# Down products on tiles of 128 tokens instead of pairs of 112

## The chip, the cores and the metric

One core of one Trainium2 chip. The metric is the device time of one execution in microseconds (us); smaller is better. The kernel before takes 450.74 us, the median of three runs (450.72 to 452.32).

The engines by the names that the profile uses: PE is TensorE's matmuls, PEld its loads of weights, DVE is VectorE, ACT ScalarE, POOL GpSimd, and SP is the SyncE engine, which only issues transfers here. A DMA is a transfer; "landing" is the time from its issue until its data has arrived and its semaphore says so.

## The reference, cut to what matters

A gated cross-attention block and a feed-forward block over 1792 tokens (32 batches of 56) of 512 features. The change lies in the second half:

```python
h = layernorm(x1)                                  # x1 = x + tanh(g) * attention(...)
pre = einsum('bsd,edf->ebsf', h, w1) + b1          # three experts, 512 x 512
act = stack([tanh(pre[0]), gelu(pre[1]), silu(pre[2])])
expert_out = einsum('ebsf,efd->ebsd', act, w2) + b2
# top 2 of 3 experts by a router's score; the coefficients are per token
moe = sum over the two ranks of top_val * expert_out[j]
out = x1 + tanh(g_ffn) * moe
```

The product with `w2` is "down", the one with `w1` is "up". In the kernel the coefficient of an expert that is not chosen is zero, so all three experts are computed and summed.

## The kernel before

The tokens go in eight duos of 224, a duo being two halves `u` of 112 (two batches each). One turn D of a software pipeline works on three duos at once: attention scores and output of duo D ("this"), context keys, normalised rows and queries of duo D + 1 ("next"), and the feed-forward part of duo D - 1 ("prev"). There are a lead, turns 0 ("first") to 7 ("last"), and a tail, turn 8, that only has "prev". Turn 1 ("second") also splits the last third of W1 and all of W2 into two float16 parts.

Each engine has one function `body(turn)` with its own order, written out by hand. Order on TensorE in a middle turn: `ctxT` (transposes of the context), scores `S0`, `S1`, transposes `hT0`, `hT1` of `h`, scores `S2`, `S3`, keys and values `KV`, `gate`, `up0`, `up1`, `PT0`, `PT1` (transposes of the softmax), `up2`, `PT2`, `PT3`, `up3`, `O0`, `O1`, `xT`, `vnorm`, `up4`, `up5`, queries `Q0`, `Q1`, then `dn0`, `rank`, `dn1`, `dn2`, `dn3`, `W0`, `W1` (the attention's output product), `dn4`, `dn5`. Turn 7 has `dn3` behind `W1`, and its `dn5` stands in the tail behind `hT`.

Every matrix operand is split into a high and a low float16 part, so a product of four blocks of 128 is 12 matmuls (`split_chain`, lines 1507 to 1509: high x high, high x low, low x high). `dn{2e+u}` multiplies the activations of expert e and half u, 112 tokens, with W2 of that expert: 112 tokens as weights of the array, 512 columns moving.

What surrounds it, by lines of the profile:

- ScalarE takes `up` from PSUM (L734) and writes the high half of the activations `act` with `round_act` (L741), two blocks at a time; VectorE writes the low half with `split_act` (L1139). `act_ready` counts these.
- `combine` (L1119 to L1124, VectorE) makes `coef` and then `coef_down`, the coefficients per token and expert; after `coef` it signals `coef_ready`. It first waits until the previous `y` is stored.
- `bias_sum(u)` (L635, L641, GpSimd): three multiplications of `b2` by `coef` and two additions, for half u. Order on GpSimd: the four `probs` scalings (L648), `bias_sum(0)`, the reciprocal roots `ln_r` of the second layernorm for both halves (L667 to L672), `bias_sum(1)`, `finish(0)`, `finish(1)` (L625: adds the bias to `y` and signals `y_ready`).
- `down(i)` (L1103, VectorE) adds PSUM times `coef_down` to `y`, for the first expert to `x1`. Order on VectorE at the end of a turn: `combine`, `split_output` (`OT`, L1177, which `W0` needs), `split_act(4)`, `split_act(5)`, `down(0)` to `down(2)`, for each half `x1` from `W0`, `W1` (L1434) with its statistics (L947, L950), `down(3)` to `down(5)`, then the next turn's scores (L1074, L1077).
- ScalarE makes `h` from `x1` and `ln_r` (L913), then `h_abs` (L920), and in the next turn `ctxT` (L774) and `hT` (L820), whose low half is VectorE's L1208.
- SP issues, in a turn: `xr` (L460), the context two duos ahead (L452), `x_sb` (L464), 16 small transfers `VB` (L482), and at the end one store of `y` (L510), for which it waits on `y_ready`.
- In the tail the bias of half 1 is VectorE's (`bias_rows`, L1109), and GpSimd adds `x1` to the bias of half 0 (`add_rows`, L629), which `down(0)` then takes.

Eight PSUM banks are handed out by the list `PLAN`; `in_turn` and `Turn.before` count the uses of a bank so that waits are constants. There is a second path ("general") for masks that need more than one window of keys; it is not run with these inputs.

Of the kernel before, what the change touches and what calls it, by code (L numbers as in the profile page):

```python
# [17 lines left out]
ALU = mybir.AluOpType  # L18
# [44 lines left out]
def flamingo_block(nc, x, ctx_rows, mask, g_attn, g_ffn, wq, wk, wv, wo, gate_w, gate_r, gate_b, w1, b1, w2, b2, out):  # L63
# [23 lines left out]
    def in_turn(turn, bank, before=None):  # L87

        n = 0
        for item, b, kind in (LEAD_PLAN if turn == "lead" else PLAN):  # L90
            if item == before:
                break
            n += b == bank and present(kind, turn)
        return n

    class Turn:
# [5 lines left out]

        def before(self, item, bank=None):

            bank = BANK[item] if item else bank
            at = in_turn(self.kind, bank, item) if item else 0
            if self.kind == "lead":
                return at
            at += in_turn("lead", bank)
            if self.kind == "first":  # L110
                return at
            at += in_turn("first", bank)
            if self.kind == "mid":
                return (self.D - 1) * in_turn("mid", bank) + at
            at += (DUOS - 2) * in_turn("mid", bank)
            if self.kind == "last":
                return at
            return at + in_turn("last", bank)

    def all_turns(body):  # L120

        body(Turn("lead", -1))
        body(Turn("first", 0))
        for D in range(1, DUOS - 1):
            body(Turn("mid", D, second=D == 1))
        body(Turn("last", DUOS - 1))
        body(Turn("tail", DUOS))

    def all_turns_general(eng, body):

        body(Turn("lead", -1, general=True))
        body(Turn("first", 0, general=True))
        body(Turn("mid", 1, second=True, general=True))
        with eng.Fori(2, DUOS - 1) as D:
            body(Turn("mid", D, general=True))
        body(Turn("last", DUOS - 1, general=True))
        body(Turn("tail", DUOS, general=True))
# [6 lines left out]
    out_v = out.rearrange("(n u p) d -> n p u d", u=2, p=U)  # L144
    ctx_v = ctx_rows.rearrange("(n b) k d -> n b k d", b=NB)

    with ExitStack() as stack:
# [19 lines left out]
        b2_sb = sb("b2_sb", [U, NE, DM])  # L167
# [90 lines left out]
        act = sb("act", [P, 2, NE, KC, 2 * U], F16)  # L258
# [11 lines left out]
        coef = sb("coef", [U, 2, NE])  # L270
        coef_down = sb("coef_down", [U, 2, NE])
        b2_part = sb("b2_part", [U, 2, DM])
        b2_sum = sb("b2_sum", [U, 2, DM])
        y = sb("y", [U, 2, DM])
# [90 lines left out]
        bias_step = sem("bias_step")  # L365
        y_ready = sem("y_ready")
# [64 lines left out]
        def _(sp):  # L431
# [22 lines left out]
            def body(turn, ahead=True):  # L454
# [31 lines left out]
                if turn.kind == "lead":  # L486
                    sp.wait_ge(consts_ready, 1)
                    spread_context_values()
                    sp.dma_start(b2_sb[:].rearrange("p e d -> p (e d)"), b2.broadcast_to([U, NE * DM])).then_inc(b2_loaded, 16)
# [12 lines left out]
                if turn.prev:  # L502
                    if turn.kind == "tail":
                        for u in range(2):
                            sp.wait_ge(y_ready, 2 * (D - 1) + u + 1)
                            sp.dma_start(out_v[D - 1, :, u, :], y[:, u, :]).then_inc(y_stored, 16)
                        return
# [4 lines left out]
            sp.sem_inc(y_stored, 1)  # L512
# [5 lines left out]
            with sp.If(one_window > 0):  # L518
                body(Turn("lead", -1))
                body(Turn("first", 0))  # L520
                for D in range(1, DUOS - 1):
                    body(Turn("mid", D), ahead=D < DUOS - 2)
                body(Turn("last", DUOS - 1), ahead=False)
                body(Turn("tail", DUOS), ahead=False)
            with sp.Else():
                body(Turn("lead", -1, general=True))
                body(Turn("first", 0, general=True))
                with sp.Fori(1, DUOS - 2) as D:
                    body(Turn("mid", D, general=True))
                body(Turn("mid", DUOS - 2, general=True), ahead=False)  # L530
                body(Turn("last", DUOS - 1, general=True), ahead=False)
                body(Turn("tail", DUOS, general=True), ahead=False)
            sp.wait_ge(y_stored, 16 * (DUOS + 1) + 1)
# [3 lines left out]
        def _(pool):  # L537
# [80 lines left out]

            def body(turn):
                D = turn.D  # L620

                def finish(u):

                    taken(pool, turn, f"dn{2 * (NE - 1) + u}")
                    g.tensor_tensor(y[:, u, :], y[:, u, :], b2_sum[:, u, :], ALU.add).then_inc(y_ready, 1)  # L625

                def add_rows(u):

                    g.tensor_tensor(b2_sum[:, u, :], b2_sum[:, u, :], x1[:, u, :], ALU.add).then_inc(rows_added, 1)  # L629

                def bias_sum(u):

                    for e in range(NE):
                        n = 10 * (D - 1) + 5 * u + 2 * e
                        g.tensor_tensor((b2_part if e else b2_sum)[:, u, :], b2_sb[:, e, :],  # L635
                                        coef[:, u, e:e + 1].broadcast_to([U, DM]), ALU.mult).then_inc(b2_step, 1)
                        if e == 0:
# [1250 lines left out]
```

## Time and profile before

| | us |
|---|---|
| median of three runs (lowest, highest) | 450.74 (450.72, 452.32) |
| the profiled execution | 450.33 |
| its span, first to last instruction | 448.6 |
| PE busy in the span | 422.0 (94%) |
| PEld, DVE, ACT, POOL busy | 342.4, 316.8, 229.5, 190.4 |
| turns 2 to 6, each | 50.9 |

The profile is one execution. Matmuls are pipelined: the time of a single one overlaps that of the next, so a stretch of them is read from starts, not from the sum of durations. Instructions that wait are not shown as busy; the idle time before one and what ended it stand in brackets. Turn D begins with its `ctxT`: turn 1 at 58.5, turn 2 at 112.27, turn 5 at 265.07, turn 6 at 316.00; turn 7 has none and begins at 366.9.

### The profile page before, as it was taken

How to read it: one execution, taken by the hardware profiler on the slowest of the kernel's cores; microseconds unless marked ns; L12 is line 12 of the kernel's file. 1: busy time of each engine (PE TensorE's matmuls, PEld its weight loads, DVE VectorE, ACT ScalarE, POOL GpSimd, SP SyncE). 2: the span in 40 equal slices, each digit the busy share in tenths (PEclk: the TensorE clock that was granted, in tenths of full speed). 3: DMA queues.
4: the chain of work that ended last, by engine and by line, in shares of the span. 5: the costliest groups of instructions: out<-in, count | busy, mean ns of one | idle time of the engine just before them, and what ended most of it. 6: DMA issues, size and time to landing. Idle time of an engine off the chain costs nothing.

```text
span 448.6 us, 9499 instructions
## 1 busy us (share of the span) xinstructions
PE 422.0 (94%) x3565; PEld 342.4 (76%) x3565; DVE 316.8 (71%) x812; ACT 229.5 (51%) x454; POOL 190.4 (42%) x276
## 2 busy tenths in 40 slices
PE   1696999999999999999999999999999998999995
PEld 1685798865998679966999679976899668866963
DVE  4668978799848669484757669485767569495692
ACT  3556668961696046831586045930586136713620
POOL 7424205007740576043650576133750566058250
PEclk9999999999999999999999999999999999999999
DMA  8889020100130004100221003100110002000101
GB/s 279 280 289 277 9 65 2 46 2 1 51 99 6 1 1 107 47 2 1 62 55 39 1 1 107 45 5 0 45 40 7 1 1 83 1 0 1 43 1 47
DMA packets 19676, 24.19 MB, mean 54 GB/s; under 512 B 12120, under 2 KB 12344, under 8 KB 19112
## 3 DMA queue, kind: packets, MB, share of 16 engines
q1 hardware_dynamic: 19192, 17.22, 14.2%
q10 hardware_dynamic: 432, 6.30, 3.7%
q8 instruction: 31, 0.51, 0.5%
q14 instruction: 21, 0.17, 0.1%
HBM read 19.31 MB, written 3.67 MB: 51 GB/s over the span
## 4 chain that ended last, share of the span: by engine, by line
PE 82%; DVE 10%; ACT 4%; issue 2%; DMA 1%; POOL 1%; DVEq 0%; ACTq 0%
PE bank L1507 21%; PE bank L1509 21%; PE bank L1508 21%; PE bank L1518 4%; PE bank L1486 3%; DVE w_slots L971 2%; PE bank L1551 2%; PE bank L1537 2%; PE bank L1557 1%; PE bank L1501 1%; DVE probs L1077 1%; DVE top L1074 1%; PE bank L1495 1%; DMA x_sb<-x 1%; ACT w_slots L704 1%
## 5 line engine op out<-in xcount | busy, mean ns | idle before, releaser
L1507 PE MATMUL bank<-hT,w_slots 128*128 128x224 f16 x384 | 99.4, 259 | 0.0
L1509 PE MATMUL bank<-hT,w_slots 128*128 128x224 f16 x384 | 99.4, 259 | 0.0
L1508 PE MATMUL bank<-hT,w_slots 128*128 128x224 f16 x384 | 99.4, 259 | 0.0
L1507 PE MATMUL bank<-w_slots,act 128*112 128x512 f16 x192 | 72.9, 380 | 0.0
L1508 PE MATMUL bank<-w_slots,act 128*112 128x512 f16 x192 | 72.8, 379 | 0.0
L1509 PE MATMUL bank<-w_slots,act 128*112 128x512 f16 x192 | 72.8, 379 | 0.0
L635 POOL TENSOR_TENSOR b_sum<-b_sb,coef 112x512 f32<-112x512 f32 x15 | 15.6, 1039 | 122.2 <-DVE coef L1122 122.2
L913 ACT ACTIVATE h<-x,ln_r 112x512 f32<-112x512 f32 x16 | 13.0, 813 | 100.6 <-POOL ln_r L672 100.6
L648 POOL TENSOR_TENSOR probs<-probs,sum_rec 112x512 f32<-112x512 f32 x31 | 32.0, 1063 | 38.6 <-DVE sum_rec L1088 38.6
L641 POOL TENSOR_TENSOR b_sum<-b_sum,b_part 112x512 f32<-112x512 f32 x30 | 40.1, 1338 | 2.4
L1507 PEld LDWEIGHTS bank<-hT,w_slots 128*128 128x128 f16 x384 | 38.7, 101 | 0.3 <-issue 0.3
L734 ACT ACTIVATE act_t<-bank,b_sb,un_up 128x224 f32<-128x224 f32 x64 | 31.0, 536 | 15.5 <-PE bank L1509 15.4
L1508 PEld LDWEIGHTS bank<-hT,w_slots 128*128 128x128 f16 x384 | 37.5, 98 | 0.0
L1509 PEld LDWEIGHTS bank<-w_slots,act 128*112 128x112 f16 x192 | 25.0, 130 | 16.5
L1509 PEld LDWEIGHTS bank<-hT,w_slots 128*128 128x128 f16 x384 | 37.5, 98 | 0.0
L1103 DVE SCALAR_TENSOR_TENSOR y<-bank,coef_down,y 112x512 f32<-112x512 f32 x32 | 23.8, 747 | 18.6 <-PE bank L1509 18.1
L1507 PEld LDWEIGHTS bank<-w_slots,act 128*112 128x112 f16 x192 | 25.0, 130 | 15.1
L1508 PEld LDWEIGHTS bank<-w_slots,act 128*112 128x112 f16 x192 | 25.0, 130 | 15.1
L635 POOL TENSOR_TENSOR b_part<-b_sb,coef 112x512 f32<-112x512 f32 x30 | 33.7, 1122 | 2.4
L1509 PE MATMUL bank<-xnT,w_slots 128*128 128x224 f16 x128 | 33.1, 259 | 0.0
L1507 PE MATMUL bank<-xnT,w_slots 128*128 128x224 f16 x128 | 33.1, 259 | 0.0
L1508 PE MATMUL bank<-xnT,w_slots 128*128 128x224 f16 x128 | 33.1, 259 | 0.0
(227 smaller groups left out, 982.6 us busy)
## 6 DMA issues: line engine op xcount, KB each, us to landing
w_slots<-w ACTq DMA_DIRECT2D x2, 3072.0 KB, 11.5
x_sb<-x SPq DMA_DIRECT2D x8, 448.0 KB, 3.7
xr<-x SPq DMA_DIRECT2D x8, 448.0 KB, 5.5
out<-y SPq DMA_DIRECT2D x7, 448.0 KB, 3.3
ctx_sb<-ctx_rows SPq DMA_DIRECT2D x32, 64.0 KB, 3.7
VB<-v_sb SPq DMA_DIRECT2D x128, 4.0 KB, 1.8
w_slots<-wq SPq DMA_DIRECT2D x1, 1024.0 KB, 6.3
w_slots<-wo SPq DMA_DIRECT2D x1, 1024.0 KB, 8.8
```

What stands on the lines that cost most here:

```text
L635: g.tensor_tensor((b2_part if e else b2_sum)[:, u, :], b2_sb[:, e, :], coef[:, u, e:e + 1].broadcast_to([U, DM]), ALU.mult).then_inc(b2_st ...
L641: g.tensor_tensor(b2_sum[:, u, :], b2_sum[:, u, :], b2_part[:, u, :], ALU.add).then_inc(b2_step, 1)
L648: g.tensor_tensor(probs[:, b], probs[:, b], sum_rec[:, b, :].unsqueeze(2).broadcast_to([U, HP * J * S, WIN]), ALU.mult).then_inc(probs_sca ...
L734: ins = a.activation(act_t[:, i % 4, m, :], bank[BANK[f"up{i}"]][:, m * 2 * U:(m + 1) * 2 * U], func, bias=bias[:, k:k + 1], scale=unscale)
L913: a.activation(h[:, u, :], x1[:, u, :], ACT.Identity, bias=ln2_r[:, u, 2:3], scale=ln2_r[:, u, 1:2]).then_inc(h_ready, 1)
L971: v.scalar_tensor_tensor(w_split[:, c, 1, :], w_slots[:, c + AHEAD, :], scale_of(c), w_split[:, c, 0, :], ALU.mult, ALU.subtract).then_inc ...
L1103: v.scalar_tensor_tensor(y[:, u, :], bank[BANK[f"dn{i}"]][0:U, :], coef_down[:, u, e:e + 1], rows[:, u, :], ALU.mult, ALU.add).then_inc(y_ ...
L1486: last = t.transpose(dst[:, k * rows:(k + 1) * rows], src[:, k * P:(k + 1) * P], ident[0:rows, 0:rows])
L1507: t.matmul(dst, left(0), right(0), start=i == 0, stop=False)
L1508: t.matmul(dst, left(0), right(1), start=False, stop=False)
L1509: last = t.matmul(dst, left(1), right(0), start=False, stop=i == len(pairs) - 1)
L1518: t.matmul(dst[j][0:U, c:c + P], QT[own(j), b, 2 * hp:2 * hp + 2, :].rearrange("p c q -> p (c q)"), KB[own(j), b], start=True, stop=False)
```

## The change

The down products no longer go by halves of 112 tokens but by tiles of 128 tokens counted over all 1792, which are 14. The tokens that are finished with duo D - 1 close one, two, two, two, one, two, two and two tiles in turns 1 to 8; with one tile, `dn1`, `dn3` and `dn5` are left out on every engine. What follows from that:

- `act` becomes a ring of 384 tokens. `round_act` and `split_act` write a duo's 224 tokens into it, in two pieces where the ring wraps (duos 1, 3, 5 and 6).
- The rows of a tile come from two halves, which lie on other partitions. SP moves the rows of `x1` to `tile_rows` (four tiles) and the coefficients to `tile_coefs` with transfers inside the chip, three or four of each per duo. `coef` and `coef_down` lie side by side, and `coef_ready` is signalled after `coef_down`.
- `down`, `finish`, `add_rows`, `bias_sum` and `bias_rows` work on 128 rows of a tile; `bias_sum(1)` and `finish(1)` go where there is one tile. `y` is gone, the sums build up in `tile_rows`, and a store is one tile.
- New waits: GpSimd's `bias_sum(0)` and VectorE's `down(0)` on the moved coefficients, `down(0)` and `x1` on the moved rows, SP on earlier stores before it moves rows into a slot. The wait on `y_stored` in `combine` goes.
- `b2_part` and `b2_sum` move into weight slots that are free by then, `b2` is loaded to 128 rows, and the general path is written out without loops.

```diff
+            absent = item in ("dn1", "dn3", "dn5") and len(turn.tiles) < 2
+    FIRST_TILE = [U * 2 * D // P for D in range(DUOS + 1)]
+    def tiles_of(D):
+        return list(range(FIRST_TILE[D], FIRST_TILE[D + 1]))
+    def pieces_of(D):
+        for u in range(2):
+            t0 = (2 * D + u) * U
+            for k in range(t0 // P, (t0 + U - 1) // P + 1):
+                a, b = max(t0, k * P), min(t0 + U, (k + 1) * P)
+                yield k, slice(a - k * P, b - k * P), u, slice(a - t0, b - t0)
+    def ring_parts(D):
+        at, n = 2 * U * D % RING, 2 * U
+        first = min(n, RING - at)
+        return [(slice(at, at + first), slice(0, first))] + ([(slice(0, n - first), slice(first, n))] if first < n else [])
+    ACT_TILES, ROW_TILES = 3, 4
+    RING = ACT_TILES * P
...
@@ SP, body(turn)
-                    sp.wait_ge(y_ready, 2 * D)
-                    carried(sp)
-                    sp.dma_start(out_v[D - 1], y[:]).then_inc(y_stored, 16)
+                    sp.wait_ge(coef_ready, D)
+                    for k, p, u, r in pieces_of(D - 1):
+                        sp.dma_start(tile_coefs[p, k % ROW_TILES, :], coefs[r, u, :]).then_inc(coefs_moved, 16)
+                def move_rows(wanted, stored):
+                    moved = [piece for piece in pieces_of(D) if (piece[0] < FIRST_TILE[D + 1]) == wanted]
+                    if moved and moved[-1][0] >= ROW_TILES:
+                        sp.wait_ge(y_stored, 16 * stored)
+                    for k, p, u, r in moved:
+                        sp.dma_start(tile_rows[p, k % ROW_TILES, :], x1[r, u, :]).then_inc(rows_moved, 16)
+                if turn.this:
+                    sp.wait_ge(ln2_stats, 2 * D + 2)
+                    move_rows(True, FIRST_TILE[D - 1] if D else 0)
+                for k in turn.tiles:
+                    sp.wait_ge(y_ready, k + 1)
+                    sp.dma_start(out_v[k], tile_rows[:, k % ROW_TILES, :]).then_inc(y_stored, 16)
+                if turn.this:
+                    move_rows(False, FIRST_TILE[D])
@@ GpSimd, body(turn)
-                    pool.wait_ge(coef_ready, D)
+                    pool.wait_ge(coefs_moved, 16 * pieces_before(D))
                     bias_sum(0)
...
-                    bias_sum(1)
-                    finish(0)
-                    finish(1)
+                    if len(turn.tiles) > 1:
+                        bias_sum(1)
+                    for u in range(len(turn.tiles)):
+                        finish(u)
@@ ScalarE, round_act
-                    a.activation(act[:, 0, e, 2 * half:2 * half + 2, :].rearrange("p m t -> p (m t)"),
...
+                    for at, part in ring_parts(D - 1):
+                        last = a.activation(act[:, 0, e, 2 * half:2 * half + 2, at], src[:, :, part], ACT.Copy,
+                                            scale=scale[:, N_ACT + e:N_ACT + e + 1])
@@ VectorE, down, combine, split_act, x1
+                    if u >= len(turn.tiles):
+                        return
+                        dve.wait_ge(coefs_moved, 16 * pieces_before(turn.D))
+                        dve.wait_ge(rows_moved, 16 * pieces_before(turn.D))
-                    v.scalar_tensor_tensor(y[:, u, :], bank[BANK[f"dn{i}"]][0:U, :], coef_down[:, u, e:e + 1],
-                                           rows[:, u, :], ALU.mult, ALU.add).then_inc(y_ready if ended else free, 1)
+                    v.scalar_tensor_tensor(row, bank[BANK[f"dn{i}"]][:], tile_coefs[:, slot, NE + e:NE + e + 1],
+                                           added, ALU.mult, ALU.add).then_inc(y_ready if ended else free, 1)
...
-                    dve.wait_ge(y_stored, 16 * (D - 1) + 1)
+                    if D > 1:
+                        dve.wait_ge(coefs_moved, 16 * pieces_before(D - 1))
...
+                    if D:
+                        dve.wait_ge(rows_moved, 16 * pieces_before(D))
@@ TensorE, do_down
+                    if u >= len(turn.tiles):
+                        return
+                    at = turn.tiles[u] % ACT_TILES * P
-                    done(f"dn{i}", split_chain(dst[0:U, :], [(lambda s, k=k: act[:, s, e, k, u * U:(u + 1) * U],
+                    done(f"dn{i}", split_chain(dst[:], [(lambda s, k=k: act[:, s, e, k, at:at + P],
```

## Rows read from the trace of the kernel before

**Rows 1.** Stages: start:end, length, busy us of PE, PEld, DVE, ACT, POOL; clock, DMA share, GB/s.

```profile
58.50:112.30 53.80, 51.59 (x430) 41.53 (x431) 45.06 (x108) 35.21 (x68) 16.27 (x25) 1.00 0.06 16
...
265.07:316.00 50.93, 50.93 (x430) 41.39 (x429) 34.83 (x89) 25.68 (x52) 22.80 (x31) 1.00 0.14 35
```

**Rows 2.** TensorE by time (start, length, what): `dn4`, `ctxT`, `hT`, `PT` around turn 6's start.

```profile
310.66 0.38 PE L1507 MATMUL bank<-w_slots,act 128*112 128x512 f16 x1
...
315.84 0.60 PE L1486 MATMUL bank<-ident,ctx_sb 128*128 128x128 f32 x4
...
317.79 0.99 PE L1486 MATMUL bank<-ident,h 112*128 112x112 f32 x8
...
327.80 0.94 PE L1537 MATMUL bank<-ident,probs 112*128 112x112 f32 x8
```

**Rows 3.** Costliest groups: one of the three lines of down products, loads of weights.

```profile
L1507 PEld LDWEIGHTS bank<-w_slots,act 128*112 128x112 f16 x192 | 25.0, 130 | 15.1
```

**Rows 4.** VectorE by time: `x1` of turn 5, with the idle time before it.

```profile
308.34 0.75 DVE L1434 SCALAR_TENSOR_TENSOR x<-bank,un_on,xr 112x512 f32<-112x512 f32 x1 [3.80 <-PE bank L1509]
```

**Rows 5.** SP's issues by time, turn 5 and the seam to turn 6.

```profile
285.18 10.90 SPq L482 DMA_DIRECT2D VB<-v_sb  x16
...
323.01 0.39 SPq L460 DMA_DIRECT2D xr<-x  x1
```

**Rows 6.** DMA issues: operation, count, KB each, median us to landing.

```profile
x_sb<-x SPq DMA_DIRECT2D x8, 448.0 KB, 3.7
...
VB<-v_sb SPq DMA_DIRECT2D x128, 4.0 KB, 1.8
```

**Rows 7.** GpSimd by time: first and last of `bias_sum(0)`, `ln_r`, `probs`.

```profile
298.32 1.04 POOL L635 TENSOR_TENSOR b_sum<-b_sb,coef 112x512 f32<-112x512 f32 x1 [15.95 <-DVE coef L1122]
...
303.54 1.27 POOL L641 TENSOR_TENSOR b_sum<-b_sum,b_part 112x512 f32<-112x512 f32 x1
310.29 0.19 POOL L667 TENSOR_TENSOR ln_r<-ln_mv,eps_col 112x1 f32<-112x1 f32 x1 [5.48 <-DVE ln_mv L950]
...
325.97 4.07 POOL L648 TENSOR_TENSOR probs<-probs,sum_rec 112x512 f32<-112x512 f32 x4 [3.52 <-DVE sum_rec L1088]
```

**Rows 8.** ScalarE by time: `h`, `h_abs`, `ctxT`, `hT` at the same seam.

```profile
311.54 0.81 ACT L913 ACTIVATE h<-x,ln_r 112x512 f32<-112x512 f32 x1 [13.28 <-POOL ln_r L672]
...
314.71 0.61 ACT L920 ACTIVATE h_abs<-h 112x512 bf16<-112x512 f32 x1
...
316.47 0.60 ACT L774 ACTIVATE ctxT_sb<-bank 128x512 f32<-128x512 f32 x1 [0.44 <-PE bank L1486]
318.43 0.98 ACT L820 ACTIVATE hT<-bank 128x448 f16<-128x448 f32 x2 [1.36 <-PE bank L1486]
```

**Rows 9.** Turn 1 by time: VectorE, VectorE, TensorE, ScalarE.

```profile
93.33 1.27 DVE L1139 SCALAR_TENSOR_TENSOR act<-act_t,scale,act 128x448 f16<-128x448 f32 x2
...
100.57 0.17 DVE L1124 TENSOR_TENSOR coef_down<-coef,un_down 112x6 f32<-112x6 f32 x1
...
101.73 0.39 PE L1507 MATMUL bank<-w_slots,OT 128*112 128x512 f16 x1 [0.74 <-DVE OT L1177]
...
114.69 0.98 ACT L820 ACTIVATE hT<-bank 128x448 f16<-128x448 f32 x2 [0.52 <-PE bank L1486]
```

**Rows 10.** Last turn and tail by time: GpSimd, VectorE, GpSimd, VectorE.

```profile
404.30 0.19 POOL L667 TENSOR_TENSOR ln_r<-ln_mv,eps_col 112x1 f32<-112x1 f32 x1 [1.59 <-DVE ln_mv L950]
...
413.35 0.75 DVE L1103 SCALAR_TENSOR_TENSOR y<-bank,coef_down,y 112x512 f32<-112x512 f32 x1 [1.32 <-PE bank L1509]
...
431.36 1.53 POOL L629 TENSOR_TENSOR b_sum<-b_sum,x 112x512 f32<-112x512 f32 x1
...
441.52 0.75 DVE L1103 SCALAR_TENSOR_TENSOR y<-bank,coef_down,y 112x512 f32<-112x512 f32 x1 [1.84 <-PE bank L1509]
```

**Rows 11.** TensorE by time: the first Gram matmuls of the lead.

```profile
10.11 1.89 PE L1495 MATMUL bank<-w_slots 128*128 128x128 bf16 x16
```

**Rows 12.** Stage behind the last matmul (columns as in rows 1; the third number from the end is the clock).

```profile
446.00:448.60 2.60, 0.00 (x0) 0.00 (x0) 0.00 (x0) 0.00 (x0) 0.00 (x0) 0.92 0.21 68
```

More of the change, by code:

```diff
@@ L89, in in_turn, with pieces_before @@
         n = 0
-        for item, b, kind in (LEAD_PLAN if turn == "lead" else PLAN):
+        for item, b, kind in (LEAD_PLAN if turn.kind == "lead" else PLAN):
             if item == before:
                 break
-            n += b == bank and present(kind, turn)
-        return n
+            absent = item in ("dn1", "dn3", "dn5") and len(turn.tiles) < 2
+            n += b == bank and present(kind, turn.kind) and not absent
+        return n
+    TILES = TOK // P
+    FIRST_TILE = [U * 2 * D // P for D in range(DUOS + 1)]
[7 more added lines that the diff above has]
+                yield k, slice(a - k * P, b - k * P), u, slice(a - t0, b - t0)
+    def pieces_before(D):
+        return sum(1 for d in range(D) for _ in pieces_of(d))
+    def ring_parts(D):
[4 more added lines that the diff above has]
+    RING = ACT_TILES * P
     class Turn:
@@ L101, in __init__, with turn_of, all_turns @@
             self.this, self.next, self.prev = (present(k, kind) for k in ("this", "next", "prev"))
+            self.tiles = tiles_of(D - 1) if self.prev else []
         def before(self, item, bank=None):
             bank = BANK[item] if item else bank
[L106 to L137, printed above, removed]
+            at = in_turn(self, bank, item) if item else 0
+            for D in range(-1, self.D):
+                at += in_turn(turn_of(D), bank)
+            return at
+    def turn_of(D, general=False):
+        kind = {-1: "lead", 0: "first", DUOS - 1: "last", DUOS: "tail"}.get(D, "mid")
+        return Turn(kind, D, second=D == 1, general=general)
+    def all_turns(body, general=False):
+        for D in range(-1, DUOS + 1):
+            body(turn_of(D, general))
     WINDOWS = KEYS // WIN
@@ L269, in flamingo_block @@
         coef2 = sb("coef2", [U, 2, 2, NE])
[L270 to L274, printed above, removed]
+        coefs = sb("coefs", [U, 2, 2 * NE])
+        coef, coef_down = coefs[:, :, 0:NE], coefs[:, :, NE:2 * NE]
+        tile_coefs = sb("tile_coefs", [P, ROW_TILES, 2 * NE])
+        tile_rows = sb("tile_rows", [P, ROW_TILES, DM])
+        b2_part = w_slots[:, CHUNKS:CHUNKS + 2, :]
+        b2_sum = w_slots[:, CHUNKS + 2:CHUNKS + 4, :]
         g_ctx = sb("g_ctx", [P, DM])
@@ L518, in _ @@
             with sp.If(one_window > 0):
[L519 to L524, printed above, removed]
-            with sp.Else():
[L526 to L533, printed above, removed]
+                for D in range(-1, DUOS + 1):
+                    body(turn_of(D), ahead=D < DUOS - 2)
+            with sp.Else():
+                for D in range(-1, DUOS + 1):
+                    body(turn_of(D, general=True), ahead=D < DUOS - 2)
+            sp.wait_ge(y_stored, 16 * TILES)
         @block.gpsimd
```

87 lines of the change are left out of this document (47 added, 40 removed).

## The prediction

> **What bounds the kernel now.** I read the stages first. Turn 5 stands for turns 2 to 6, which agree within 0.01 us: TensorE is busy for the whole 50.93 us, every other engine for 35 us or less. Turn 1 is longer, 53.8 us, and TensorE idles 2.2 of them [rows 1]. So a matmul that goes from a full turn is time, until something that was hidden comes late. What could come late is read at the seam of two turns: the chain from the router's coefficients over GpSimd's `bias_sum(0)` to `ln_r`, `h`, the transposes `hT`, and on to the next turn's scores and `probs`.
>
> **The matmuls.** A down product is 12 matmuls. In turn 5 `dn4` begins at 310.66 and the transposes behind `dn5` at 315.84 [rows 2]: 5.18 us for 24, 0.216 us each, 2.59 us a product. Before there are 3 x 192 = 576 of them [rows 3], after 42 products of 12 = 504. The 72 that go are 15.5 us, 7.8 in each of the two turns with one tile, 1 and 5 (224 D / 128 rounded down gives 1, 3, 5, 7, 8, 10, 12, 14 finished tiles). A product that stays moves the same 512 columns. Its weights are 128 rows instead of 112; their load takes 130 ns and lies under the 216 of the matmul before [rows 3], and would at 200.
>
> **Turn 5 on TensorE.** In the coordinates of the old trace, without `dn1` and `dn3` everything from `W0` on comes 5.18 us earlier: `dn4` at 305.48, and then, without `dn5`, the context's transposes at 308.07. Context and first scores take 1.95 us (315.84 to 317.79), so the transposes of `h` could begin at 310.0 instead of 317.79 [rows 2].
>
> **What is late there.** Coefficients now reach GpSimd and VectorE through SP. `coef_ready` comes with `coef_down`, one instruction and 0.2 us later, at 298.44 [rows 7, 9]; then SP issues three small transfers for duo 4. SP is free: its 16 `VB` transfers are issued by 296.08 [rows 5]. The trace has no transfer of 24 bytes a row. The nearest is `VB`, 4 KB in small pieces, 1.8 us to land; the far end is `x_sb`, 448 KB, 3.7 us [rows 6]. I take 1.8, and 0.45 us from issue to issue, between the 0.39 of `xr` and the 0.68 of `VB` [rows 5]: 298.44 + 0.1 + 2 x 0.45 + 1.8 = 301.24, 2.9 us after the old start of `bias_sum(0)`. That sum took 6.5 us, 298.32 to 304.81; at its shortest instructions (three of 1.04, two of 1.27, gaps of 0.08) it is 6.0 [rows 7]. VectorE's `act` halves, which ran beside it, are over by then, so I take 6.3.
>
> It ends at 307.5. Before, GpSimd then waited 5.48 us for the first `ln_r`; now it runs straight into both, 1.25 us each (310.29 to `h` at 311.54): 310.0 [rows 7, 8]. VectorE is not the limit: `x1` follows `W1` at 305.7 and its statistics are done by 307.6. The second `h` starts at 310.0; ScalarE has 0.75 us of it and 1.9 of `h_abs` and `ctxT` before the copy of `hT` (314.71 to 318.43 less two waits), so 312.7 against 318.43 [rows 8]. VectorE's low halves, scores and sums follow in one piece, and so does GpSimd's `probs`; its second block ended at 328.0, and TensorE took it at 328.2, in the middle of the eight transposes from 327.80 [rows 2, 7]: 0.2 us of slack. **Turn 5 gives 5.7 + 0.2 = 5.9 us of 7.8.** Bounds: 4.0 with 3.7 us of landing, 7.8 if the chain is no limit.
>
> **Turn 1.** VectorE is the limit here: it still splits the weights W2, and TensorE waits for `OT` until 101.73 [rows 9]. Without `dn1` and `dn3` it only waits longer, so 5.2 us are gone at once. `dn5` leaves 2.6. `coef_ready` at 100.74 gives landed coefficients at 103.5, the sum to 109.8, `ln_r` to 112.3, and the copy of `hT` at 115.0, 0.3 us later than the old 114.69 [rows 9]; with the slack of 0.2 I charge 0.1, bounds -2 and +2.6.
>
> **Turns with two tiles, 2, 3, 4 and 6.** The same delay, with up to four transfers: the sum ends near 308, and `ln_r` is wanted at 310.29 [rows 7]. Free: 2.4 us in GpSimd's wait, 1.36 more in ScalarE's before `hT` [rows 8]. VectorE's `down(0)` now waits for both transfers; behind it are `down(1)`, `down(2)` and `x1`, and VectorE sat 3.8 us before `x1` [rows 4]. Where the ring wraps (turns 2, 4, 6, 7) six `round_act` and six `split_act` become two instructions each. I price one more instruction at 0.2 us (VectorE's smallest here takes 0.17 [rows 9]), 1.2 us a turn on each of two engines that idle 16 and 25 us of it [rows 1]; without that cover it would be 1.2 us in each of the four turns.
>
> **SP.** Past `VB` nothing else waits behind the coefficients. At the seam the rows of `x1` (448 KB a duo), two stores instead of one and a wait for those stores come before `xr` and the context. SP issued `xr` at 323.01, and `W0` of that turn is over 30 us away [rows 5]: 5 us later still costs nothing. The rows are wanted a turn after they start, so `down(0)`'s wait for them is free.
>
> **Last turn and tail.** In turn 7 GpSimd waits 1.59 us before `ln_r`; with the sum 3.2 us later `h` comes 1.6 later, and so do the low halves of `hT`. Before, they ended 1.32 us ahead of `dn5`, behind which the gate's matmuls stand, and ScalarE held idle time between its copies; about 0 to 0.3 is lost [rows 10]. In the tail `add_rows` (431.36 to 432.9) ends 2.8 us later, at 435.7; `down(0)`, VectorE's three `bias_rows` and `down(1)` to `down(3)` take 0.75 us apiece, to 441.0, and `down(4)` is wanted at 441.52 [rows 10]. Free by 0.5. I charge 0.1 for both.
>
> **Sum.** 5.9 - 0.1 - 0.1 = 5.7 us. The profiled execution took 450.33 us (span 448.6 and 1.73 around it): 444.6. The median of the three runs lies 0.41 above it, so I forecast **445.0**.
>
> **Rivals.**
> - *The chain does not bind* (quicker landing, shorter sum): turn 5 gives 7.8 and turn 1 2.6, 440.3 us. For it: it takes 1.8 us less on the chain, and SP and the sum are the parts that no row fixes. Against: two unknown parts would both have to be short. 0.13.
> - *TensorE's clock falls in turn 1.* Without `dn1` and `dn3`, and with `dn2` waiting for `split_act(3)` until 94.6, TensorE stands from 97.4 to 101.73, 4.3 us [rows 9]. After 9 us without work in the lead, the Gram matmuls took 118 ns for 128 columns, where later 512 take 216: the lower level, 1.2 GHz, and the higher one [rows 2, 11]. At the end the granted clock of 446.0 to 448.6 averages 0.92; if it was 0.5 where it fell, it fell about 4.1 us after the last matmul [rows 12]. 4.3 us lies on that edge. `W0` and `W1` at the lower level cost 5.2 us: `W1` ends at 112.1, and `x1`, `ln_r`, `h` and `hT` follow about 2.5 us later than in the old trace: 447.4. 0.16. The Trainium skill (TensorE: Matmul & The Clock Gate, HAM oscillation) says that a long enough pause in TensorE's work brings its throttled clock back, so that the work behind it starts cold; by that rule this change would pay in turn 1, and the rows above neither show nor exclude it.
> - *The transfers land late, the gain is swallowed.* With 3.3 us to land, 1.5 more, turns 1 and 5, turn 7 and the tail lose another 1.5, 1.5, 1.3 and 1.0: 450.3. 0.12.
> - *Slower.* The same place from a landing of 4.0 us on: 2.2 + 2.2 + 2.0 + 1.7 = 8.1 us eat the 5.7 and 2.4 more. At 4.2 us it is 453.8. For it: `x_sb` is near with 3.7. Against: it is 448 KB, these are under 3, and at 298 the queue holds nothing else. 0.06.
> - *It doesn't do what it says*: matmuls on 128 rows run slower and pay for the 72. Their load would have to grow from 130 ns past 216 [rows 3]. 0.02, about 449.
>
> **How the numbers follow.** 0.51 for the forecast (443.5 to 446.5). The range 440.0 to 449.0 leaves out the slower case and most of the swallowed gain, 0.17. A measurement of this kernel can tell about 0.5% from no change, 2.25 us. Faster by more (under 448.5): 0.51 + 0.13 + 0.16, and 0.01 of the last, 0.81; within: 0.13; slower: 0.06.
>
> **What would show it.** 504 down matmuls 0.216 us apart; turn 5 near 45 us, turn 1 near 53.9, the other middle turns at 50.9; GpSimd's idle time before `ln_r` gone in turns 1 and 5, about 2.4 us in the others; coefficients landed 2.8 us after `coef_down`; in turn 1 a wait of 4.3 us before `W0`, and the pace of the matmuls behind it. I am wrong if small transfers take over 3 us, if two-tile turns leave 50.9 us, or if TensorE waits where no row here shows a wait.

## The result and the profile after

The changed kernel took 448.17 us (median of 7 runs, 445.19 to 449.42) beside 452.07 of the kernel before: a ratio of 0.992, interval 0.990 to 0.994. A second set gave 447.64 (8 runs, 444.95 to 450.91) beside 451.89: 0.992, 0.989 to 0.995. The forecast was 445.0, from 450.74 for the kernel before. Of the 5.7 us that it promised, 3.9 are there beside the 452.07 measured with the change, and 2.6 beside the 450.74 of earlier. The runs of the change lie 6 us apart; those of the kernel before lie 2 apart, at two levels, 450.5 and 452.0. The spread of the change is what had to be explained.

The profiled execution is one of the quickest, 445.19 us with a span of 443.5. Stages of the changed kernel (start:end, length, busy PE, PEld, DVE, ACT, POOL, clock, DMA share, GB/s): turns 1, 2, 5 and 6, which answer to [rows 1].

```profile
58.76:112.42 53.66, 46.56 (x393) 36.81 (x394) 41.96 (x105) 34.52 (x67) 14.45 (x23) 0.94 0.09 23
112.42:163.79 51.37, 51.08 (x429) 39.12 (x428) 34.39 (x95) 28.27 (x61) 17.77 (x28) 1.00 0.18 48
...
265.63:308.77 43.14, 43.14 (x393) 35.58 (x392) 31.41 (x86) 23.05 (x47) 18.72 (x23) 1.00 0.17 47
308.77:360.92 52.15, 50.89 (x427) 38.83 (x426) 34.37 (x95) 28.41 (x61) 19.25 (x33) 1.00 0.12 32
```

Turn 5 is 7.8 us shorter than in [rows 1]. Turn 1 has 5.0 us less TensorE work and is only 0.14 us shorter, at a mean clock of 0.94. For the comparisons below I measure from the first gate product of a turn to that of the next, which in the kernel before and in all variants is the same point of the work. Span and turns, in us, from each trace:

| | first gate product | turn 1 | 2 | 5 | 6 | last | rest | span |
|---|---|---|---|---|---|---|---|---|
| before | 64.47 | 53.81 | 50.93 | 50.93 | 49.10 | 42.03 | 35.5 | 448.6 |
| changed, profiled first | 64.70 | 53.89 | 51.38 | 43.85 | 50.18 | 42.03 | 35.6 | 443.5 |
| changed, a run of 450.99 (a2) | 66.52 | 53.65 | 51.37 | 44.70 | 50.20 | 45.51 | 35.5 | 449.3 |

Turns 3 and 4 take 50.9 in all. In the first trace of the change turns 5 and 6 together gain 6.0 us, turns 1 and 2 lose 0.5, the rest 0.4: 448.6 - 6.0 + 0.5 + 0.4 = 443.5.

The chain that holds turn 5 (start, length, engine, line, operation; in brackets the idle time before it and what ended it): coefficients, their transfers, the bias sum, `ln_r`, `h`, TensorE's transposes.

```profile
299.08 0.17 DVE L1157 TENSOR_TENSOR coefs<-coefs,un_down 112x6 f32<-112x6 f32 x1
299.27 1.86 SPq L521 DMA_DIRECT2D tile_coefs<-coefs  x3
302.39 2.16 POOL L656 TENSOR_TENSOR w_slots<-b_sb,tile_coefs 128x512 f32<-128x512 f32 x2 [19.28 <-DMA tile_coefs<-coefs]
307.09 1.27 POOL L662 TENSOR_TENSOR w_slots<-w_slots 128x512 f32<-128x512 f32 x1
308.44 0.19 POOL L689 TENSOR_TENSOR ln_r<-ln_mv,eps_col 112x1 f32<-112x1 f32 x1
310.88 0.81 ACT L938 ACTIVATE h<-x,ln_r 112x512 f32<-112x512 f32 x1 [0.36 <-POOL ln_r L694]
311.84 0.38 PE L1524 MATMUL bank<-ident,h 112*128 112x112 f32 x2 [0.51 <-ACT h L938]
```

The idle time before `ln_r` of [rows 7] is gone: from 302.39 on GpSimd runs without a stop into `ln_r`. TensorE waits 0.5 us for `h` where before it waited for nothing.

And turn 1: `W0` on TensorE by time,

```profile
101.84 0.65 PE L1545 MATMUL bank<-w_slots,OT 128*112 128x512 f16 x1 [4.11 <-DVE OT L1213]
```

and the stages where TensorE stands and after (columns as above; the third number from the end is the clock):

```profile
100.00:101.00 1.00, 0.00 (x0) 0.00 (x0) 0.93 (x5) 0.00 (x0) 0.00 (x0) 0.83 0.00 0
101.00:107.00 6.00, 5.16 (x13) 2.67 (x14) 4.11 (x8) 0.00 (x0) 2.66 (x3) 0.50 0.02 1
```

The last matmul before ended at 97.7. The clock fell 2.9 us later, in the pause, to its lower level (1.2 GHz) and stayed there to 107.5: the first 13 of the 24 matmuls of `W0` and `W1` are 0.43 us apart instead of 0.216.

### The profile page after: what moved, and what is told of

Same layout as the page of the kernel before. It is cut to its first block, busy times and chain, and to the rows that moved or that the text cites. A ratio compares the mean times of both kernels' runs of the same rounds, so it can differ in the third digit from the quotient of the medians.

```text
span 443.5 us, 9451 instructions
## 1 busy us (share of the span) xinstructions
PE 411.8 (93%) x3493; PEld 319.8 (72%) x3493; DVE 308.8 (70%) x830; ACT 232.9 (53%) x478; POOL 173.5 (39%) x264
## 4 chain that ended last, share of the span: by engine, by line
PE 71%; DVE 15%; ACT 5%; POOL 4%; issue 2%; DMA 1%; SPq 0%; DVEq 0%; ACTq 0%; POOLq 0%
PE bank L1545 19%; PE bank L1547 19%; PE bank L1546 19%; PE bank L1556 3%; DVE w_slots L996 2%; PE bank L1524 2%; PE bank L1589 2%; DVE probs L1102 2%; PE bank L1575 2%; DVE top L1099 2%; POOL probs L670 1%; DVE sums L1111 1%; PE bank L1533 1%; PE bank L1595 1%; DMA x_sb<-x 1%
## 5 line engine op out<-in xcount | busy, mean ns | idle before, releaser
L656 POOL TENSOR_TENSOR w_slots<-b_sb,tile_coefs 128x512 f32<-128x512 f32 x39 | 41.1, 1055 | 150.9 <-DMA tile_coefs<-coefs 148.8
L1545 PE MATMUL bank<-w_slots,act 128*128 128x512 f16 x168 | 63.7, 379 | 1.6 <-DVE act L1174 1.6
L1547 PE MATMUL bank<-w_slots,act 128*128 128x512 f16 x168 | 63.7, 379 | 0.0
L1546 PE MATMUL bank<-w_slots,act 128*128 128x512 f16 x168 | 63.7, 379 | 0.0
L1135 DVE SCALAR_TENSOR_TENSOR tile_rows<-bank,tile_coefs,tile_rows 128x512 f32<-128x512 f32 x40 | 29.1, 748 | 19.4 <-PE bank L1547 13.9
L662 POOL TENSOR_TENSOR w_slots<-w_slots 128x512 f32<-128x512 f32 x26 | 33.2, 1278 | 2.0
L749 ACT ACTIVATE probs<-probs 112x512 f32<-112x512 f32 x32 | 20.2, 630 | 23.4 <-DVE probs L1102 23.3
L1545 PEld LDWEIGHTS bank<-w_slots,act 128*128 128x128 f16 x168 | 16.8, 100 | 19.3 <-issue 1.6
L1547 PEld LDWEIGHTS bank<-w_slots,act 128*128 128x128 f16 x168 | 16.4, 98 | 19.8
L1545 PE MATMUL bank<-w_slots,OT 128*112 128x512 f16 x64 | 25.6, 399 | 5.0 <-DVE OT L1213 5.0
```

What stands on the lines that cost most here:

```text
L662: g.tensor_tensor(b2_sum[:, u, :], b2_sum[:, u, :], b2_part[:, u, :], ALU.add).then_inc(b2_step, 1)
L749: a.activation(at, at, ACT.Exp).then_inc(probs_ready, 1)
L1135: v.scalar_tensor_tensor(row, bank[BANK[f"dn{i}"]][:], tile_coefs[:, slot, NE + e:NE + e + 1], added, ALU.mult, ALU.add).then_inc(y_ready ...
L1545: t.matmul(dst, left(0), right(0), start=i == 0, stop=False)
L1546: t.matmul(dst, left(0), right(1), start=False, stop=False)
L1547: last = t.matmul(dst, left(1), right(0), start=False, stop=i == len(pairs) - 1)
```

## Experiments

Theory A, formed from the first trace: turn 1's pause lets TensorE's clock fall, and that takes back part of the gain and makes the runs vary. Theory B, in the expectations, is that the spread comes from elsewhere. Theory C, told below, came later, from the trace of a run of 451 us.

### The change once more (a0), and turn 1 kept busy (e1)

> The changed kernel once more, beside the three that follow. Its runs lay between 445.2 and 449.4 us, and the profiled one showed TensorE's clock at the lower level from 100.7 to 107.4 us, in turn 1, where the engine had nothing to do for 4.1 us. Theory A (the clock sets the missing 3 us): the runs spread again over some 4 us, and a profile of a slower run shows the lower level over more of W0, W1 and dn4. Theory B (the spread is elsewhere, in the lead's loads): turn 1 is 53.7 us again in the profile, and the stretch before 58.8 us differs. About 448 us in both.

Measured: 447.64 us as told above; its trace is that of the first within 0.2 us.

e1 repeats in turn 1 a product where `dn1` and `dn3` stood:

```diff
 if u >= len(turn.tiles):
+    if D == 1 and i in (1, 3):
+        at = turn.tiles[0] % ACT_TILES * P
+        split_chain(item(f"dn{i}", turn)[:], [...the product of tiles[0]...])
     return
```

> One part: in turn 1 TensorE multiplies again where dn1 and dn3 stood (24 matmuls on the one tile into banks that nobody reads), so that it does not stand idle for long before W0; everything else as in the changed kernel. Theory A (clock): the granted clock stays 1.00 through turn 1, W0 and W1 take 2.59 us each, turn 1 is 0.5 us shorter than the 53.7 of the changed profile, and the runs move together near 444.7 us, 3 us under the changed kernel's median. Theory B: the clock stays up too, but the runs spread over 4 us as before and the median gains 0.5 us or less.

Measured: 445.62 us (5 runs, 444.70 to 446.05), ratio 0.986 (0.984 to 0.989). The wait before `W0` is 0.64 us and the clock stays up in turn 1:

```profile
100.00:110.00 10.00, 9.36 (x44) 4.84 (x43) 9.08 (x19) 0.03 (x1) 4.09 (x4) 1.00 0.02 2
```

TensorE multiplies 24 times more, and the kernel is 2 us quicker. That looked like theory A, but the trace doesn't add up to it: turns 1 and 2 take 104.74 us together, against 105.27 in the first trace of the change. The clock cost 0.5 us, not 2.

### GpSimd's order (e2), and both (e3)

```diff
+late = turn.this and len(turn.tiles) == 1
-if turn.prev:
+if turn.prev and not late:
     ...bias_sum(0)
 ...ln_r of both tiles
+if late:
+    pool.wait_ge(coefs_moved, 16 * pieces_before(D))
+    bias_sum(0)
```

> One part: in turns 1 and 5 GpSimd makes the two ln_r before bias_sum(0), so that the sum and its wait for the moved coefficients no longer stand ahead of h. If the sum is what holds turn 5 at 6.0 of 7.8 us, TensorE's wait between the two transposes of h at turn 6's start (0.51 us) goes, and turns 5 and 6 together give 7.5 us or more: 1.5 us less than the changed kernel in its own profile, near 446.5 where the changed kernel is near 448. If ScalarE's chain or probs hold it, under 0.5 us. The clock still falls in turn 1.

Measured: 446.05 us (6 runs, 445.05 to 448.12), ratio 0.989 (0.986 to 0.992). Turn 5 is 43.32 and turn 1 stays 53.65, its clock fallen. Turns 5 and 6 together give 6.5 us and not the 7.5 expected: TensorE no longer waits between the two transposes of `h`, but its two waits for `probs` from GpSimd in turn 6, 0.31 and 0.43 us, stay as in the change.

> Both parts together. Without the clock's fall and without the sum ahead of h, turn 1 is bound by VectorE's OT and by W0, W1, dn4: about 1.2 us shorter than before the change; turns 5 and 6 give 7.5. Theory A: 442 us, runs within 1.5 us of each other. Theory B: about 445.5, spread over 4 us.

Measured: 442.61 us (5 runs, 441.52 to 443.09), ratio 0.980 (0.978 to 0.982): quicker than both kernels. Turns 5 and 6 give 7.4 us here, with one wait of 0.28 us for `probs` left. Turns 1 and 2 take 102.6 us against 105.0 in e2, which differs only in the 24 repeated matmuls. So the clock is worth 2.5 us in turn 1 once the chain over the coefficients is out of the way; with that chain in place it hides all but 0.5 of them.

### One turn of the two at a time (f1, f2), and two more traces (a2, b2)

f1 repeats all three products in turn 1 (the condition is `D == 1`), f2 all three in turn 5 (`D != 1`).

> The changed kernel, but in turn 1 TensorE multiplies again where dn1, dn3 and dn5 stood (the products go to banks that nobody reads), so only turn 5 saves TensorE work. Theory A (in turn 1 the saving is taken back and made to vary by TensorE's clock, turn 5 gains 6.0 us in every run): turns 1 and 2 take the 104.7 us together that they take in the kernel before (53.8 + 50.9, between the first gate products of the turns), turns 5 and 6 stay 6.0 shorter, so the span is 448.6 + 0.2 - 6.0 + 0.2 = 443.0, or 1.6 more where the clock falls in the prologue as in the trace of e1: 444.7 or 446.3 us, the median about 445.5 and all runs within 2 us. Theory B (what makes the changed kernel vary is in turn 5 or in machinery that all turns share): runs over 4 us apart as in the changed kernel, median about 447.6.

Measured: 445.80 us (4 runs, 444.95 to 446.96), ratio 0.989 (0.986 to 0.992); turn 5 43.83, turns 1 and 2 104.76.

> The changed kernel, but in turn 5 TensorE multiplies again where dn1, dn3 and dn5 stood, so only turn 1 saves TensorE work, 24 matmuls for one weight tile less of each of 3 experts. Theory A: turn 5 has its 50.9 us again, turns 1 and 2 lose 0.5 together as in the profiled run of the change, and more in other runs: 448.6 + 0.2 + 0.5 + 0.2 = 449.5 in the best run, 451.3 us, the median 453 to 454, slower than the kernel before although TensorE has 36 matmuls (7.8 us) less to do; runs 4 us apart. Theory B: within 0.3% of the kernel before (451.9), runs within 2 us.

Measured: 451.31 us (10 runs, 450.80 to 453.11), ratio 1.002 (1.000 to 1.004). Turns 1 and 2 take 105.1 us against 104.7 of the kernel before: 36 matmuls fewer, and nothing gained. `W0` waits 4.11 us here too and its stretch stands at half the clock:

```profile
102.00:108.00 6.00, 4.52 (x11) 2.43 (x12) 4.68 (x12) 0.00 (x0) 2.08 (x2) 0.50 0.02 1
```

Its runs lie 2.3 us apart, as those of the kernel before, though turn 1 is that of the change. The record has each run's mean granted clock: here the six runs at 0.991 or more lie from 450.80 to 451.38 us, the four at 0.988 from 452.62 to 453.11. Theory A expected 453 to 454 and 4 us: as the reason for the spread of the change it falls. The whole gain comes from turn 5.

> The changed kernel once more, for a second trace of it. Theory A: where the time is above 446 us the trace shows further stretches at TensorE's lower level beside that of 100.8 to 107.4 us, in the prologue (1.6 us, as in e1) or in turn 1, and turns 5 and 6 are as before (43.8 and 50.2 us). Theory B: turns other than 0 to 2 are longer, at the full clock.

Measured: 450.99 us; its row stands in the table above. Against the first trace it loses 1.8 us ahead of turn 1, 0.85 in turn 5 and 3.5 in the last turn, and turn 1 is no longer. The prologue is theory A's (23.5 to 26.9 us at half the clock). Turn 5 is not: it runs at the full clock. Its GpSimd waits for the coefficients (first row), and so it does in the last turn (second row), where TensorE then waits for `h` (third and fourth):

```profile
304.83 2.16 POOL L656 TENSOR_TENSOR w_slots<-b_sb,tile_coefs 128x512 f32<-128x512 f32 x2 [20.16 <-DMA tile_coefs<-coefs]
...
399.65 1.04 POOL L656 TENSOR_TENSOR w_slots<-b_sb,tile_coefs 128x512 f32<-128x512 f32 x1 [19.80 <-DMA tile_coefs<-coefs]
407.92 0.29 PE L1524 MATMUL bank<-ident,h 112*128 112x112 f32 x1 [1.52 <-ACT h L938]
409.10 0.90 PE L1524 MATMUL bank<-ident,h 112*128 112x112 f32 x4 [0.61 <-ACT h L938]
```

and there its clock falls, as the stage of these 4 us shows:

```profile
409.00:413.00 4.00, 3.90 (x13) 1.89 (x14) 1.16 (x2) 2.04 (x6) 3.69 (x5) 0.57 0.00 2
```

From the first issue on SP to GpSimd's first instruction it is 3.99 us in turn 5 (304.83 - 300.84) instead of 3.12, and 5.50 in the last turn (399.65 - 394.15) instead of 3.64. The DMA view of that last stretch, 393.5 to 400.5, shows what else moved (queues: packets, MB, share; then issues: count, KB, us to landing):

```profile
q8 instruction: 1, 0.02, 0.8%
tile_coefs<-coefs SPq DMA_DIRECT2D x1, 1.5 KB, 1.7
tile_coefs<-coefs SPq DMA_DIRECT2D x1, 1.1 KB, 1.8
tile_coefs<-coefs SPq DMA_DIRECT2D x1, 1.9 KB, 1.8
tile_coefs<-coefs SPq DMA_DIRECT2D x1, 0.8 KB, 3.6
```

One block of instructions (q8, one packet) comes in while the coefficients are under way, and the transfer of 0.8 KB lands after 3.6 us. **Theory C**: such a fetch, crossing the coefficients in turn 5 or the last turn, is what parts the runs. Over the twelve traces of the changed kernel and its variants there are 96 sets of these transfers, eight to a trace. In 16 of them the slowest transfer lands after 2.2 to 3.6 us, and in each of the 16 a q8 packet starts while the set is under way, between 0.1 us ahead of the first issue and 3.4 us behind it. In the other 80 the slowest lands after 1.8 to 1.9 us, and no q8 packet starts between the first issue and the last landing (one starts 0.15 us ahead of a first issue; that set has the 1.9). In the two traces at 445.2 us the fetch of turn 5 comes 4.1 us after the first issue, when the last of its three transfers had landed, in a2 1.8 us after it. Between two q8 packets TensorE executes some 254 matmuls and loads of weights in the mean, so the fetches are read as TensorE's own.

The trace of e2 (446.04 us) has a second late set in the last turn, where e2 keeps the change's order:

```profile
396.21 2.16 POOL L656 TENSOR_TENSOR w_slots<-b_sb,tile_coefs 128x512 f32<-128x512 f32 x2 [19.25 <-DMA tile_coefs<-coefs]
404.50 0.57 PE L1528 MATMUL bank<-ident,h 112*128 112x112 f32 x4 [0.81 <-ACT h L942]
```

A fetch crosses it, and GpSimd starts 4.56 us after the first issue (396.21 - 391.65) instead of 3.64, 0.92 late. That turn takes 43.43 us instead of 42.03. Some 0.5 of the 1.4 us belongs to another fall of the clock, at the turn's start (g1 below has it alone); what is left is the 0.9 of the late coefficients.

> The kernel before once more, for a second trace of it: its runs lie at 450.5 and at 452.0 us. If the clock in the prologue parts them, a run at 452.0 shows some 4 us at the lower level between 20 and 30 us, the first gate products 1.5 us later than the 64.5 of the first trace, and all turns from there as long as in the first trace (53.8, 50.9 x4, 49.1, 42.0).

Measured: 450.74 us, at the lower of the two levels: first gate product at 64.94, turns as in the first trace, no stretch at half the clock ahead of the end. The upper level was not met in a trace. Six traces of the changed kernel and its variants show some 3.4 us at half the clock between 22.9 and 28 us and the first gate product at 66.1 to 66.5, 1.6 us late, which is the step between the two levels; for the kernel before it is argued, not shown. In the sets of a0, f1 and g1 all runs of the kernel before above 451.5 us have a mean granted clock of 0.995 or 0.996, but so have some at the lower level.

### The fetches moved (g1), the coefficients made late (g2), the wait taken away (i1)

```diff
 do_keys_values()
+for _ in range(24):
+    t.matmul(item("vnorm")[:, 0:1], ...half_ident..., row_any_bf[:], start=True, stop=True)
 do_norms("norms_o", N_O, N_W1, 2)
```

> The changed kernel with 24 one-column matmuls more on TensorE, in its pause of 2 us in the prologue (20.2 to 22.5 us), into a bank that nobody reads: as many instructions as e1 adds in turn 1, so that every later block of TensorE's instructions is fetched that much earlier against the work, and the work of turns 1 to 7 itself is as in the change. Theory C (what makes the changed kernel vary is a 16 KB instruction fetch that in some runs crosses the coefficients' transfers in turn 5 or the last turn; the trace at 451.0 us has one in each and coefficients 0.9 and 1.9 us late, the traces at 445.2 us have none): the fetches lie as in e1, before the coefficients, turn 5 stays at 43.8 and the last at 42.0 in all runs; runs 445.0 to 447.0 (the clock in the prologue, 1.6 us), median about 446, while the clock still falls in turn 1. Theory A (TensorE's pause in turn 1 makes the runs vary): as the changed kernel, 445 to 451 us, median 447.6. The matmuls themselves cost at most 0.2 us.

Measured: 445.72 us (6 runs, 444.69 to 447.21), ratio 0.988 (0.986 to 0.991). The fetch of turn 5 now lies between 298 and 299 us, ahead of the coefficients' first issue at 300.85, and the coefficients of turn 5 and the last turn land in 1.7 to 1.8 us. The DMA view of 298 to 299 us, and that of 300.5 to 304.5:

```profile
q8 instruction: 1, 0.02, 8.7%
...
tile_coefs<-coefs SPq DMA_DIRECT2D x1, 2.6 KB, 1.8
tile_coefs<-coefs SPq DMA_DIRECT2D x1, 0.4 KB, 1.7
tile_coefs<-coefs SPq DMA_DIRECT2D x1, 2.2 KB, 1.8
```

Turn 1 is 54.07 with its clock fallen, and even the prologue's fall is there in the trace, of the slowest run. The last turn takes 42.49 us, not 42.0: the clock falls at its start, from 368.66 to 372.07, 1.2 us after the end of a pause of 0.43 us in TensorE's work. The first trace of the change has the same pause and no fall.

Of the 16 runs of the change eleven are above 447.3 us, of g1's six none. The medians alone say less than that: the sets were taken apart (a0 and g1 on different chips), and the kernel before has a median of 450.61 beside g1, against 452.07 and 451.89 beside the change. The mean granted clock tells the two causes apart. Eight runs of the change have 0.990 to 0.992, as the first trace has with turn 1's fall and the one at the end; they lie from 444.95 to 449.42 us. The three of g1 with 0.990 or 0.991 lie from 444.69 to 444.87, and its other three, with 0.983 to 0.987, from 446.57 to 447.21. At the same clock the change varies by 4.5 us and g1 by 0.2. So theory A is not the reason for that spread, and theory C holds, on few runs. e1 is read anew: its 24 matmuls moved the fetches as well (that of turn 5 lies 2.75 us ahead of the first issue). That this was most of its 2 us is argued from g1, not shown.

```diff
 sp.wait_ge(coef_ready, D)
+if D in (3, 5, 7):
+    for n in range(3):
+        sp.dma_start(spare[0:16, 3 * D + n, :], ident[0:16, 0:2 * NE]).then_inc(spare_moved, 16)
```

> The changed kernel with three more small transfers (16 rows of 24 bytes from a constant to a tile that nobody reads) on SP ahead of the coefficients' transfers in turns 3, 5 and 7, so that the coefficients land some 1.9 us later (three issues of 0.62 us). Read by turns, between the first gate products. Theory of the prediction (in a turn of one tile the coefficients' landing is on the path at 1:1, in a turn of two tiles it has over 2 us of slack): turn 3 stays 50.9, turn 5 is 43.8 + 1.9 = 45.7. Last turn: 42.0 + 1.9 if only h is late, and up to 3.5 more than 42.0 if TensorE's clock falls in the pause as in the trace at 451.0 us. Rival (late coefficients are hidden): turn 5 43.8 and last turn 42.0.

Measured: turn 3 50.92; turn 5 48.85, the turn behind it 49.07; last turn 46.48. GpSimd and TensorE in turn 5, then in the last turn:

```profile
305.53 2.16 POOL L661 TENSOR_TENSOR w_slots<-b_sb,tile_coefs 128x512 f32<-128x512 f32 x2 [22.25 <-DMA tile_coefs<-coefs]
313.80 0.98 PE L1529 MATMUL bank<-ident,h 112*128 112x112 f32 x4 [2.82 <-ACT h L943]
...
402.36 2.16 POOL L661 TENSOR_TENSOR w_slots<-b_sb,tile_coefs 128x512 f32<-128x512 f32 x2 [20.87 <-DMA tile_coefs<-coefs]
410.63 0.57 PE L1529 MATMUL bank<-ident,h 112*128 112x112 f32 x4 [2.59 <-ACT h L943]
```

A fetch fell on both sets, so that they came 3.0 and 2.9 us later, not 1.9 (from the coefficients' last instruction to GpSimd's first: 6.27 against 3.31 us, and 6.75 against 3.83). `h`'s transposes follow 1:1 in turn 5: they begin 14.54 us after the coefficients (313.80 - 299.26) instead of 11.64 (310.72 - 299.08), 2.9 later. Then TensorE's clock falls in the pause, and the turn is 5.0 us longer in all, of which turn 6 gives 1.1 back. Of the two-tile turns, turn 3 pays nothing for 1.9 us.

i1 is e2 with the same order in the last turn: `late = turn.this and (len(turn.tiles) == 1 or turn.kind == "last")`.

> As e2 (on GpSimd ln_r ahead of the bias sum of the first tile in turns 1 and 5), and so in the last turn too: in these three turns h no longer waits behind work that needs the coefficients. TensorE has the change's work alone, and its fetches stay where they are. Theory C: late coefficients find nothing on the path, so the runs lie between 444.3 and 446.5 us (only the clock in turn 1, which stays, and in the prologue, 1.6 us in some runs), median about 445.3. Theory A: as e2, up to 448.1, median 446.

Measured: 445.45 us (4 runs, 444.11 to 446.77). In its trace a fetch crosses the coefficients in turn 5 and in the last turn, and neither turn pays for it. The DMA view of the last turn, 390 to 397 us, and then TensorE by time:

```profile
q8 instruction: 1, 0.02, 0.8%
tile_coefs<-coefs SPq DMA_DIRECT2D x1, 1.9 KB, 2.2
tile_coefs<-coefs SPq DMA_DIRECT2D x1, 0.8 KB, 3.1
```

```profile
402.75 0.55 PE L1528 MATMUL bank<-ident,h 112*128 112x112 f32 x4
```

TensorE begins `h`'s transposes without a wait; turn 5 takes 43.14 us, the last 42.01. (The stretch behind the last gate products is 1.6 us longer than in the change. The tail's coefficients are issued 14.0 us behind the last gate product instead of 11.6, and a fetch crosses them. In h1 below, with the same order, it is 12.8 us and no fetch, and that stretch is as in the change.)

### Everything together (h1)

e3 with i1's order, and 14 matmuls of 128 columns into an unread bank in TensorE's pause of the prologue.

> The best version so far (e3: TensorE multiplies on in turn 1, and ln_r goes first on GpSimd in turns 1 and 5; 442.6) with two things more: ln_r first in the last turn too, and 14 matmuls of 128 columns in TensorE's pause of the prologue (20.2 to 22.5 us). If the clock in the prologue (1.6 us in e3's trace) falls for that pause, it no longer does: 442.6 - 1.6 = 441.0 us, all runs within 1 us. If not: 442.5.

Measured: 442.90 us (4 runs, 441.44 to 443.98), ratio 0.983 (0.980 to 0.986): as e3. The clock no longer falls at 23 us but at 37.9, behind a pause further on, and the first gate product comes at 65.62: the fall was moved, and 1 us is still lost. Only the quickest run, 441.44 us, has a mean granted clock of 1.000, the other three 0.996.

## Why the prediction was right and wrong

**The matmuls and turn 5: right.** There are 504 down matmuls (three lines of 168), 0.216 us apart. Turns 5 and 6 gain 6.0 us where 5.9 were forecast, and by the chain that was named. Its terms: first transfer issued 0.2 us after `coef_down` began instead of 0.1, spaced by 0.63 us instead of 0.45, landed after 1.8 us as taken; sum 6.0 instead of 6.3; GpSimd straight into `ln_r`. The errors nearly cancel, so that 6.0 beside 5.9 is partly luck. In i1, with the coefficients out of the path, the two turns give 7.1 of the 7.8.

**Two-tile turns: right, but for the last.** Turns 3 and 4 stay at 50.9 us, GpSimd still waits 2.1 to 2.7 us before `ln_r` there and in turns 2 and 6 (2.4 forecast), and g2 shows that turn 3 pays nothing for coefficients 1.9 us later. The last turn closes two tiles too, and has no such wait left.

**Turn 1: nothing gained, as forecast; two reasons are there, and either is enough.** With the chain over the coefficients in place and the clock up (e1), turns 1 and 2 take 104.74 us, as in the kernel before: that is the forecast's reason. With the chain out of the way and the clock fallen (e2) they take 105.03: that is the rival's. With both it is 105.27 (the change), with neither 102.56 (e3). The pause came as worked out, 4.11 us for 4.3, and the clock did fall in it. That rival had 0.16 and was priced at 2.4 us more, with all 24 matmuls of `W0` and `W1` at the lower level; 13 were, and it cost 0.5 us, because the chain over the coefficients ends almost as late. The rule of the Trainium skill (TensorE: Matmul & The Clock Gate, HAM oscillation), that a pause long enough brings back the throttled clock, holds here in that order: 4.1 us without a matmul, then 13 matmuls at half speed. It is not the whole of it: in e2 and g1 the clock also fell behind a pause of 0.43 us.

**The median: the step that failed is the landing time.** The sum took "1.8 us to land" as a constant from the rows of `VB` [rows 6], and the last turn was charged, with the tail, 0.1 us. In the quickest executions that stands: 445.2 us, and 443.5 of span, against a forecast of 444.6 for the profiled one. But the landing is 1.8 us only when nothing crosses it; the last turn of a2 has one of 3.6 us, over the 3 us that the prediction itself named as a sign of being wrong. The price of a late one was even worked out, as the rival that swallows the gain; it was treated as one value for the whole kernel, yes or no. It is neither: it varies from run to run and turn to turn. It costs nothing in turn 3 (g2), 0.85 us for 0.87 us in turn 5 (a2), about 0.9 for 0.9 in the last turn of e2, and 3.5 us for 1.9 in the last turn of a2, where the clock falls behind it. That last one no rival had. How much of the median this is: at a granted clock of 0.990 to 0.992 the eight runs of the change have their middle at 446.9 us, the three of g1 at 444.75, 2.1 us apart, where the forecast missed by 2.6 to 3.2 us. The remainder is of the size of what the prologue's fall gives a median (1.6 us in some of the runs). These shares are estimates; of the change, only runs at 445.2 and 451.0 us were traced.

The Trainium skill (Runtime: NRT & Kernel Launch, Instruction fetch mechanics) says that an engine's instructions are refilled in blocks of 16 KiB over a DMA queue of their own and that the cost of crossing a block is mostly hidden. The size agrees (the profile of the changed kernel has 30 packets and 0.49 MB for q8, 16 KB each). That the cost is hidden agrees with the kernel before, whose turns 2 to 5 take 50.93 to 50.95 us in two traces whichever packets fall into them; it does not hold for small transfers that are in flight meanwhile.

**What stays open.** Why the same program fetches a block 4.1 us after the coefficients' first issue in one run and 1.8 in another; whether late coefficients make up all of a run like that at 449.42 us, whose mean clock is as high as in the quickest; why the clock falls at the start of the last turn in two traces and not in the others; and whether the upper level of the kernel before is the prologue's clock.

## What to carry to other kernels

A small transfer put on a chain that has no slack brings in the spread of its landing, not its median: look at what else the DMA engines may carry in that moment, instruction blocks among them, and price each place with its own slack. If the consumer has work that doesn't need the transferred data, put that first, as `ln_r` ahead of the bias sum: it made late coefficients free in turn 5 and the last turn. And before matmuls that go are counted as gain, ask whether the pause they leave behind lets TensorE's clock fall: in turn 1 that alone was enough to make 36 matmuls, 7.8 us, worth nothing (e2). When two sets of runs are compared, compare runs of the same granted clock, where the record has it.

## What the runs showed of the hardware

- Where a 16 KB instruction fetch starts while transfers of 0.4 to 2.6 KB are under way, the slowest of them landed after 2.2 to 3.6 us instead of 1.8 (16 sets of 96).
- What TensorE executes earlier moves its later fetches against the work: with 24 short matmuls more in the prologue (g1) the fetch of turn 5 lay 2.9 us ahead of the coefficients' first issue, 4.1 behind it in the first trace of the change. Without any change of the program it moved by 2.3 us (a2).
- The load of 128 columns of weights is quicker than that of 112: 98 ns in the changed kernel against the 130 of [rows 3]. The changed kernel's own loads of 112 columns, for `W0` and `W1`, take 136.

```profile
L1547 PEld LDWEIGHTS bank<-w_slots,act 128*128 128x128 f16 x168 | 16.4, 98 | 19.8
```

- TensorE's clock, once fallen in turn 1, stayed at its lower level for 6.8 us, though matmuls ran in the last 5.7 of them. In e2 and g1 it fell 1.4 and 1.2 us after the end of a pause of 0.43 us, with matmuls running, and stayed down for 3.4 us.
